# Clearing the second edge pass's tables in portions inside the sort's loop

**Profile.** How to read it: one execution, slowest core, us unless ns; L and a number is a source line. 1 busy time by engine, 2 the same in 40 slices (tenths; PEclk the granted TensorE clock), 3 DMA queues, 4 the chain that set the end, 5 groups by cost and what they waited for, 6 DMA issues and landing times. The chain is left out here.

```text
span 4457.7 us, 82826 instructions
## 1 busy us (share of the span) xinstructions
PE 3615.5 (81%) x18610; PEld 2194.8 (49%) x18610; DVE 2997.1 (67%) x7732; ACT 2100.7 (47%) x7925; POOL 2486.4 (56%) x1919
## 2 busy tenths in 40 slices
PE   4888853499989999999999999866878788388786
PEld 3666641244444444454454454334555555255554
DVE  8666641266656665666666566446888888599998
ACT  4444422254545545555555555225666666333332
POOL 2777760344434434443443443055888888688887
PEclk9999996699999999999999999668999999798988
DMA  2111113212222212221221222027999989500000
GB/s 52 28 28 28 29 40 99 77 48 53 58 51 54 58 48 51 55 55 48 57 57 50 52 59 52 27 58 188 195 197 200 200 192 201 98 15 15 14 0 19
DMA packets 419262, 324.24 MB, mean 73 GB/s; under 512 B 184001, under 2 KB 347468, under 8 KB 418717
## 3 DMA queue, kind: packets, MB, share of 16 engines
q1 hardware_dynamic: 298215, 204.53, 16.5%
q0 software_dynamic: 120752, 116.79, 14.5%
HBM read 215.36 MB, written 105.72 MB: 72 GB/s over the span
## 5 line engine op out<-in xcount | busy, mean ns | idle before, releaser
L1021 POOL DMA_INDIRECT room<-src_rows,room x416 | 404.8, 973 | 1119.8 <-DMA room<-in_order 845.7
L1230 ACT ACTIVATE room<-ps 128x164 f32<-128x164 f32 (+7 forms) x1105 | 430.8, 409 | 879.3 <-PE ps L1440 421.2
L1763 POOL DMA_INDIRECT aggs<-room x416 | 656.4, 1578 | 161.4 <-issue 80.1
L1075 DVE TENSOR_TENSOR room<-ps,room 128x512 f32<-128x512 f32 x520 | 329.0, 682 | 347.1 <-PE ps L1347 346.7
L1021 POOL DMA_INDIRECT room<-dst_rows,room x416 | 461.3, 1109 | 140.6 <-issue 140.6
L540 POOL DMA_INDIRECT in_order<-room x416 | 409.8, 985 | 217.6 <-issue 122.8
L1064 DVE SCALAR_TENSOR_TENSOR room<-ps,room 128x128 f32<-128x128 f32 (+1 forms) x1664 | 455.4, 335 | 109.7 <-PE ps L1364 85.3
L1364 PE MATMUL ps<-room 96*128 96x480 f32 x832 | 384.4, 584 | 1.4 <-DVE room L1064 1.4
L1280 ACT ACTIVATE room<-ps,room 128x32 f32<-128x32 f32 (+1 forms) x1664 | 328.9, 314 | 90.1 <-PE ps L1355 90.1
L2182 ACT ACTIVATE room<-ps 128x500 f32<-128x500 f32 (+1 forms) x350 | 169.9, 499 | 362.9 <-PE ps L2231 308.7
L1876 PE MATMUL ps<-room 128*128 128x352 f32 x832 | 325.3, 474 | 0.0
(11 more groups left out here) (298 smaller groups left out, 7785.2 us busy)
## 6 DMA issues: line engine op xcount, KB each, us to landing
room<-proj_rows SPq DMA_DIRECT2D x416, 272.0 KB
sums<-room SPq DMA_DIRECT2D x416, 82.0 KB
room<-in_order SPq DMA_DIRECT2D x208, 52.0 KB, 2.0
aggs<-room SPq DMA_DIRECT2D x4, 2109.4 KB
room<-aggs SPq DMA_DIRECT2D x20, 390.6 KB
proj_rows<-room SPq DMA_DIRECT2D x1, 7171.9 KB
in_order<-room POOLq DMA_INDIRECT x416, 2.1
room<-src_rows,room POOLq DMA_INDIRECT x416
```

Source lines behind the costliest of these rows:

```text
L1021: nc.gpsimd.indirect_dma_start(to[b][:, t * D:(t + 1) * D], None, table, bass.IndirectOffsetOnAxis(ap=e_pay[q][:, t, c:c + 1].bitcast(I32) ...
L1075: nc.vector.tensor_tensor(by_tile(prod[k]), ps[:, at:at + 2, 256 * half:256 * half + 256].rearrange("p b (i e) -> p b i e", i=2), by_tile( ...
L1230: nc.scalar.activation(out_, in_, ACT.Copy, scale=scale).then_inc(ev.sem, 1)
L1763: nc.gpsimd.indirect_dma_start(aggs[t], bass.IndirectOffsetOnAxis(ap=m_first[k.off % 4][:, t:t + 1], axis=0), m_msg[b][:, t, :], None, com ...
```

**Old kernel.**

| what | value |
|---|---|
| time, median of 3 runs (lowest to highest) | 4469.06 us (4467.81 to 4479.61) |
| the profiled execution's own time, its span | 4459.48 us, 4457.7 us |
| sort | ends at about 645 us |
| first edge pass | about 645 to 2780 us |
| TensorE busy, 120 to 640 us, granted clock | 441.5 of 520 us, 1.00 |
| TensorE busy, 672 to 704 us, granted clock | 29.8 of 32 us, 0.95 |
| TensorE busy, 704 to 812 us, granted clock | 1.5 of 108 us, 0.52 |
| TensorE busy, 812 to 850 us, granted clock | 8.4 of 38 us, 0.54 |
| DMA, 120 to 640 us; 704 to 812 us | 28 GB/s; 99 GB/s |
| clear of `proj_rows` | 1 DMA of 7171.9 KB |
| clear of `aggs` | 4 DMAs of 2109.4 KB |

**Task.**

```python
h = relu(layernorm(x))
x = x + L0(h, ...)          # per edge: gather both ends, tensor products, softmax over dst,
                            # segment_sum of the weighted values by dst
h = relu(layernorm(x))
xj0, xj1 = h[col]           # second pass: rows by dst, in order of the sorted edges
msgs = tp(xj0, xj1, e0, e1, wm000, wm011, wm101, wm110) + lin(xj0, xj1, lm0, lm1)
agg  = segment_sum(msgs, row, num_segments=N)       # added up by src
x = x + h + tp(h, agg) + lin(h)
```

**Change tried.** The five large clearing DMAs at the head of the first edge pass are gone. In the sort, SyncE calls `clear_rows` after the load and the row store of a group: in every trip of the loop (four groups) once, behind the second group, and five times in the groups ahead of and behind the loop. Each of the 27 calls issues five DMAs, one of 125 rows of `proj_rows` (272 KB) and four of 125 rows of an `aggs` table (78 KB each). The zeros are set by GpSimd at the start of the sort; the tile is 544 wide and no longer 160. The waits on the end of the clearing in the node stage count 135 DMAs and no longer five.

```diff
-        zeros = part(D)[0:P]
+        zeros = part(PW)[0:P]
...
+        CLEARED = SLOTS // P
...
+                def clear_rows(g):
+
+                    k, u = g.off // 4, g.off % 4
+                    if not isinstance(g.i, int):
+                        if u != 1:
+                            return
+                        n = Group(g.i, 2, 1, CLEARED)
+                    elif k == 2 and u > 1:
+                        n = Group(0, u - 2, 1, CLEARED)
+                    elif k == GE // 4 - 1 and u < 3:
+                        n = Group(0, CLEARED - 3 + u, 1, CLEARED)
+                    else:
+                        return
+                    for table, width in [(proj_rows, PW)] + [(t, D) for t in aggs]:
+                        sp.dma_start(table.rearrange("(p j) c -> p j c", p=P)[:, bass.ds(n.number(1), 1), :],
+                                     zeros[:, 0:width].unsqueeze(1)).then_inc(rest_cleared, 16)
+
                 def body(g):
                     if not (isinstance(g.i, int) and g.off < 4):
                         load(g)
                     make_rows(g, store_made)
+                    clear_rows(g)
+
+                sp.wait_ge(zeros_made, 1)
...
+                nc.gpsimd.memset(zeros, 0.0).then_inc(zeros_made, 1)
...
-                sp.wait_ge(cleared3, 2)
+                sp.wait_ge(cleared3, 1)
...
-                sp.dma_start(proj_rows.rearrange("(p j) (k c) -> p (j k) c", p=P, k=4),
-                             zeros[:, 0:PW // 4].unsqueeze(1).broadcast_to([P, SLOTS // P * 4, PW // 4])
-                             ).then_inc(rest_cleared, 16)
-                for k in range(T):
-                    sp.dma_start(aggs[k].rearrange("(p j) c -> p j c", p=P), zeros.unsqueeze(1).broadcast_to([P, MSG_ROWS // P, D])
-                                 ).then_inc(rest_cleared, 16)
...
-                nc.gpsimd.memset(zeros, 0.0).then_inc(cleared3, 1)
...
-                sp.wait_ge(rest_cleared, 16 * (1 + T))
+                sp.wait_ge(rest_cleared, 16 * (1 + T) * CLEARED)
...
-                pool.wait_ge(rest_cleared, 16 * (1 + T))
+                pool.wait_ge(rest_cleared, 16 * (1 + T) * CLEARED)
```

More of the change, by code:

```diff
@@ L333, in build @@
         node_weights_loaded, node_weights_scaled = Count(sem("node_weights_loaded"), 16), sem("node_weights_scaled")
-        starts_made = sem("starts_made")
+        starts_made, zeros_made = sem("starts_made"), sem("zeros_made")
         tables_stored, rest_cleared = sem("tables_stored"), sem("rest_cleared")
```

**Predicted.** The prediction took the gap behind the clearing at the head of the first edge pass to lie wholly on the path to the end. 4469 - 140 + 8 gives 4337 us, range 4312 to 4380.

**After the run.** Change in run time: -2.9%.

The changed kernel takes 4344.3 us (median of 4 runs, 4335.7 to 4359.5) against 4474.3 us for the kernel before (median of 4 runs, 4467.8 to 4480.6): a ratio of 0.9713, 95% interval 0.9679 to 0.9747. That is 130 us less.

The account below looks back on a forecast made before the run.

Parts of the forecast that it names:

- this gain: Head of the first edge pass: removing the gap behind the clearing gives back about 140 us.
- TensorE's wait of 136 us: Head of the first edge pass: TensorE, out of work after three groups, waits 136.1 us; nearly all comes back.
- the clock's share: After the gap TensorE resumes at a granted clock of 0.54; removing the gap should give back some 5 us more.
- the queue as the cause: Head of the first edge pass: SyncE, held at the clears until 803.5 us, only then issues edge group 3's load.
- 0.3 us for every portion: Sort: allowance for delay beyond the slack, 0.3 us per clearing portion, 8 us in all.
- the loop's order alone: Sort: the load behind a portion is issued one group, about 5 us, later, so is held up little.
- a portion as 5.4 us: Sort: 15,610 KB took about 146 us, so a 578 KB portion takes roughly 5.4 us of the same queue.
- The slack: Sort: a load issued at 386.7 us lands in about 1.9 us, is read at 391.4 us; some 2.9 us spare.
- The prediction's way to end slower: Sort: SyncE held, scatters sharing DMA engines; 27 portions stall 6 us or so each, 162 us, time 4491 us; slower 0.03.

**Why the prediction was right.**

**What the time was lost to.** The main cause is one hole on the path, made by loads that stood behind the whole clearing on SyncE's queue. The kernel before issued 15,610 KB of clears at the head of its first edge pass; the load of edge group 3 went out 147 us after the first of them, and the step from edge group 2 to 3 took 155.2 us. With the change it takes 15.2 us. The prediction put this gain at about 140 us: TensorE's wait of 136 us and, by its estimate, some 5 us for the lower clock behind it. The two traces give 139.5 us. The wait was read rightly; the clock's share was smaller than the estimate. TensorE ran at its lower level for 5.6 us after the wait, and the matmuls that fell there took 5.8 us, against 3.9 us for the same ones of the next group, so it cost some 2 us.

**That the division makes the gain, and not the stage.** The prediction named the queue as the cause, and did not say whether the sort was the better place. With the five clearing DMAs issued whole in the sort, the same hole opened there, 159.2 us of TensorE's wait, and the kernel took 4496.1 us, 1.0053 times the one before. With the 27 portions left in the first edge pass the kernel took 4335.5 us, at least as fast as with them in the sort. So of these two stages either will do.

The Trainium skill, in "DMA: Bandwidth & Descriptors", section "Queues, rings and completion order", says that SyncE has one row of rings and that each DMA engine takes the descriptors of a ring in order. The trace agrees: with the clearing whole in the sort, the load issued as soon as SyncE was free, at 271.9 us, let TensorE start only at 296.9 us, 25 us later, where such loads land in about 2 us (median) when nothing stands ahead of them. SyncE was held at that load itself for 20.7 of the 25 us. In the kernel before, the load of group 3, issued from 803.5 us on, has its first packets at 824.3 us, when the last of the clearing's are moving; these end at 827.3 us.

**The terms that were mis-sized.** The prediction allowed 0.3 us for every portion, 8 us in all; in the traces the sort lost 15.5 us, about twice that, and its division was further off. The 22 portions in the loop cost 1.1 us together, 0.05 us each. The five outside the loop cost nearly all the rest, 5.8 us ahead of it and 7.9 us behind it, and it was two loads that paid: each was issued straight behind a portion that held SyncE for over 3 us, and TensorE waited 5.7 us for the one and 8.2 us for the other. The prediction reckoned with the loop's order alone, portion, then a whole group's time, then a load. It also took the 146 us for which SyncE was held as the time of the transfer, and so a portion as 5.4 us: by their packets the clears took 169 us (658.2 to 827.3 us), and a portion takes 7.0 us.

That the sum came out so close is in part luck. The prediction took 132 us off a time of 4469 us, and the medians show 130 us off 4474.3 us, although the sort's loss was 7.5 us larger than allowed. The traces, without the part that goes with the clock, give 124 us, and the runs of the changed kernel alone spread over 24 us.

**The slack was as narrow as it looked.** In the loop the prediction found some 2.9 us between the landing of a load and its use, and held that the load behind a portion is hardly late, since it comes a group later. That load is 3.3 us late, and not because SyncE is held: it waits for scatters, which land late while the portion is moving. The slack took nearly all of it; from 150 to 600 us TensorE waits for a load three times, 0.9 us in all. With portions 23% larger in the loop and none outside it the tail lost nothing, but the load was 4.1 us late, each portion in the loop cost 0.47 us, and the kernel took 4347.9 us. The prediction's way to end slower, in which SyncE is held and the scatters share the portion's DMA engines, is what the trace shows, but at a small part of its price: 0.05 us for a portion in the loop and not 6 us.

Four things stay open. With the larger portions, the remainder ahead of the loop holds SyncE for 4.3 us right ahead of the sort's next loads, and TensorE's wait for the first of them is 13.8 us, against 11.4 us in the kernel before; whether the small pieces of the remainder or its place does this was not tried. The differences between 4335.5, 4344.3 and 4347.9 us are near the spread of the runs, so that the order of these three rests on the stages in the traces more than on the times. Whether the clears would have stopped the edge pass from another engine's queue was not tried. Nor was a clearing that is faster by itself: the clears of the kernel before kept between five and six of the 16 DMA engines busy (961 us of packet time in 169 us), and one that used more of them would, as an estimate from these numbers, have left a shorter hole.

**What to carry to other kernels.**

As here, a large transfer that nobody waits for need not be free when it is issued ahead of loads on the same queue: look in the trace for an issue that holds its engine, and for the load behind it. Divide it so that one piece, with its issue, fits the slack of the loads behind it, and issue a piece only where a step's time follows before the next load, or where the loads go out long before they are used; then it may lie even in the stage it used to stop. Count what the load itself waits for, too: here a piece held up the load by way of scatters that landed late. Read the slack in the groups ahead of and behind the loop as well, since the order of issue is another there.

**What the runs showed of the hardware.**

**An issue can cost nothing or hold the engine.** In the kernel before, the first clearing DMA, of 7171.9 KB, took SyncE 0.93 us to issue; the four of 2109.4 KB behind it took 145.71 us. In the changed kernel the four `aggs` DMAs of a portion, always of the same size, held it for 2.97 us in the loop and for 4.48 us in the tail, behind another portion. So here the size of a DMA alone did not tell what its issue costs; that the issue waits for room in the queue is a reading that fits, and no trace shows what it waits for.

**The clock's part in the spread of the runs.** The edge pass's loop (its groups 16 to 103) took 1730.1 us in the kernel before and 1746.0 us in the changed one, with the same instructions. In these stretches the trace has TensorE at its lower level, 1.2 GHz, for 204.8 and 245.8 us. The other three traces, in the order of the experiments, have 228.7 us of the lower level with 1736.4 us, 242.3 with 1745.5, and 259.4 with 1752.9. A line through the five loses 0.43 us for each microsecond at the lower level, and all lie within 3 us of it. With one trace for each kernel it is not shown that the change leaves the clock alone, but the runs of one kernel do differ in it. It also orders those of the changed kernel:

| time, us | mean granted clock |
|---|---|
| 4335.7 | 0.931 |
| 4340.3 | 0.929 |
| 4348.3 | 0.926 |
| 4359.5 | 0.923 |

So the 24 us of spread between these four runs of one kernel go with the clock. A single pair of traces would have told of 100 us gained (spans of 4457.7 and 4357.7 us); the account by stages and the medians tell of 124 and 130 us.
